# Issuing the copies of the high key words from ScalarE's DMA queue in a gated cross-attention block

### Which function is being tuned?

```python
Q = _linear(query, Wq, bq); K = _linear(key, Wk, bk); V = _linear(value, Wv, bv)   # 512 -> 512, 16 heads
qk = jnp.einsum('bhqd,bhkd->bhqk', Q, K)
scores = qk / math.sqrt(dk)
mean_sim, max_sim = scores.mean(axis=(-2, -1)), scores.max(axis=-1).mean(axis=-1)
probs = jax.nn.softmax(scores, axis=-1)
entropy_proxy = jnp.var(probs, axis=-1, ddof=1).mean(axis=-1)
hidden = gelu(_linear(feats, w1, b1)); hidden = gelu(_linear(hidden, w2, b2))
t = jnp.exp(jnp.clip(_linear(hidden, w3, b3), LOG_T_MIN, LOG_T_MAX))[..., None]
attn = jax.nn.softmax(qk / (2.0 * t), axis=-1)
x = x + tanh(g_xattn) * _linear(attn @ V, Wo, bo)
x = x + tanh(g_ffn) * ffn(_layernorm(x))
```

### What was edited?

In batches 1 to 7 the two copies of a unit's high words are issued by ACT, on its own queue, right behind the activation that writes them (for units 4 and 6 behind the exponentials that come next). ACT waits first until the slot in `k4` is free, then for its own activation. SP still issues the low copies, with the waits that it had. Batch 0 stays as it was.

```diff
@@ SP, stack_keys
                 sp.wait_ge(k_hi_done, KU * b + u + 1)
-                for r in (0, 2):
-                    sp.dma_start(f32(k4[r::4, k_slot(b, g), :, halves[n]]), f32(kh[:, s, halves[n]])).then_inc(k4_in[s], 16)
+                if b == 0:
+                    for r in (0, 2):
+                        sp.dma_start(f32(k4[r::4, k_slot(b, g), :, halves[n]]), f32(kh[:, s, halves[n]])).then_inc(k4_in[s], 16)
                 sp.wait_ge(k_lo_done, KU * b + u + 1)
@@ ACT
+            def stack_high(b, u):
+
+                g, n = K_UNITS[u]
+                s = (4 * b + g) % 2
+                i = b - 1
+                if u >= 4:
+                    act.wait_ge(st_ready, NST * i + (KT if u < 6 else 2 * KT))
+                elif i:
+                    act.wait_ge(st_ready, NST * i)
+                else:
+                    act.wait_ge(rows_set, 2)
+                act.wait_ge(k_hi_done, KU * b + u + 1)
+                for r in (0, 2):
+                    act.dma_start(f32(k4[r::4, k_slot(b, g), :, halves[n]]), f32(kh[:, s, halves[n]])).then_inc(k4_in[s], 16)
@@ ACT, the steady loop
                 key_high(b, 0)
+                stack_high(b, 0)
                 key_high(b, 1)
+                stack_high(b, 1)
                 gelu(i, 0)
                 key_high(b, 2)
+                stack_high(b, 2)
                 gelu(i, 1)
                 key_high(b, 3)
+                stack_high(b, 3)
                 inverse_t(i)
...
                 key_high(b, 4)
                 pair(i, 1)
                 pair(i, 2)
+                stack_high(b, 4)
                 exp1(b, 4)
                 exp1(b, 5)
                 key_high(b, 5)
+                stack_high(b, 5)
                 pair(i, 3)
                 exp1(b, 6)
                 key_high(b, 6)
                 pair(i, 4)
                 pair(i, 5)
+                stack_high(b, 6)
                 exp1(b, 7)
                 exp1(b, 8)
                 key_high(b, 7)
+                stack_high(b, 7)
                 pair(i, 6)
```

### Where does the old version spend its time?

How to read it: one execution, slowest core, us unless ns; L and a number is a source line. 1 busy time by engine, 2 the same in 40 slices (tenths; PEclk the granted TensorE clock), 3 DMA queues, 4 the chain that set the end, 5 groups by cost and what they waited for, 6 DMA issues and landing times.

```text
span 810.9 us, 12926 instructions
## 1 busy us (share of the span) xinstructions
PE 645.5 (80%) x4902; PEld 543.7 (67%) x4902; DVE 512.8 (63%) x1001; ACT 393.3 (49%) x684; POOL 346.1 (43%) x335
## 2 busy tenths in 40 slices
PE   0726876999799799899879899989855768788187
PEld 0726754898698698688769779869733557778044
DVE  7932349487377467657647738848647663356885
ACT  0245434465366356455546536637632663686200
POOL 9500081058158338426606905815654534354000
PEclk9967885999999999999999989999976876889579
DMA  9588621531621711522333162152550011010002
GB/s 244 189 295 221 175 103 37 208 112 33 213 85 39 234 56 57 183 89 83 104 142 111 36 210 103 41 192 84 219 150 31 4 50 53 5 48 0 0 1 82
DMA packets 51169, 87.57 MB, mean 108 GB/s; under 512 B 14943, under 2 KB 42719, under 8 KB 49059
## 3 DMA queue, kind: packets, MB, share of 16 engines
q1 hardware_dynamic: 43076, 73.02, 27.5%
q10 hardware_dynamic: 8030, 13.72, 5.3%
HBM read 41.35 MB, written 4.92 MB: 57 GB/s over the span
## 4 chain that ended last, share of the span: by engine, by line
PE 58%; DVE 16%; DMA 9%; ACT 7%; POOL 4%; issue 2%; SPq 2%; ACTq 1%; POOLq 0%; DVEq 0%
PE psum L562 32%; PE psum L663 9%; PE psum L648 6%; PE psum L680 5%; DMA k<-kl 5%; PE psum L890 4%; DMA w_seen<-in_f_w 2%; DMA x<-in_x 2%; SPq L332 2%; DVE tok_scale L1493 2%; POOL e_sum L445 2%; DVE e_stats L1231 1%; DVE neg_max L1225 1%; ACT conv L1185 1%; PE psum L856 1%
## 5 line engine op out<-in xcount | busy, mean ns | idle before, releaser
L1225 DVE TENSOR_REDUCE neg_max<-psum 100x1 f32<-100x722 f32 x128 | 113.9, 891 | 85.1 <-PE psum L648 84.9
L445 POOL TENSOR_TENSOR e_sum<-e_sum,e 128x400 f32<-128x400 f32 (+1 forms) x128 | 134.2, 1048 | 74.2 <-ACT e L994 67.9
L982 ACT ACTIVATE e<-psum,neg_max 100x722 f32<-100x722 f32 x128 | 110.2, 862 | 104.7 <-DVE neg_max L1225 97.9
L1231 DVE BATCH_NORM_STATS2 e_stats<-e 100x6 f32<-100x361 f32 x256 | 123.4, 524 | 4.8 <-ACT e L982 4.7
L445 POOL TENSOR_TENSOR e_sum<-e 128x400 f32<-128x400 f32 x32 | 33.8, 1056 | 191.9 <-ACT e L994 174.0
L562 PE MATMUL psum<-ctx_lo,wk_hi 128*128 128x360 f32 (+1 forms) x256 | 90.0, 352 | 24.3 <-POOL ctx_lo L422 24.3
L663 PEld LDWEIGHTS psum<-qs,k 128*128 128x128 f32 (+1 forms) x768 | 96.9, 191 | 8.2 <-ACT e L994 6.8
L994 ACT ACTIVATE e<-psum 128x400 f32<-128x400 f32 x192 | 87.0, 502 | 27.5 <-PE psum L663 24.7
L663 PE MATMUL psum<-qs,k 128*128 128x100 f32 (+1 forms) x768 | 94.8, 268 | 5.8 <-ACT e L994 5.8
L648 PE MATMUL psum<-k,q 128*100 128x362 f32 (+1 forms) x256 | 75.4, 378 | 30.2 <-DMA k<-kl 17.8
L562 PE MATMUL psum<-ctx_hi,wk_hi 128*128 128x360 f32 (+1 forms) x256 | 87.2, 341 | 0.0
(11 more groups left out here) (178 smaller groups left out, 1180.5 us busy)
## 6 DMA issues: line engine op xcount, KB each, us to landing
k<-kh SPq DMA_DIRECT2D x64, 181.0 KB, 3.5
ctx_raw<-in_ctx_t SPq DMA_DIRECT2D x8, 1444.0 KB, 7.8
k<-kh SPq DMA_DIRECT2D x64, 180.0 KB, 3.2
w_seen<-in_f_w ACTq DMA_DIRECT2D x16, 512.0 KB, 4.6
k<-kl SPq DMA_DIRECT2D x32, 181.0 KB, 4.8
k<-kl SPq DMA_DIRECT2D x32, 180.0 KB, 3.7
q<-q_parts SPq DMA_DIRECT2D x24, 200.0 KB, 2.9
qs<-q_soft_hl ACTq DMA_DIRECT2D x24, 200.0 KB, 2.8
```

What stands on the lines that cost most here:

```text
L445: pool.tensor_tensor(acc, e2[0:n, (v - 1) % NE, :] if kt == 1 else acc, e2[0:n, v % NE, :], ALU.add).then_inc(e2_added, 1)
L982: nc.scalar.activation(e1[:, h % 2, :], scores_of(h % 2), ACT.Exp, bias=neg_max[:, stat_col(h) : stat_col(h) + 1]).then_inc(e1_ready, 1)
L1225: dve.tensor_reduce(neg_max[:, s : s + 1], scores_of(h % 2), AX.X, ALU.max, negate=True).then_inc(max_done, 1)
L1231: last = dve.bn_stats(e_stats[:, h, n, :], e1[:, h % 2, HALF * n : HALF * (n + 1)])
```

### What were the times without the change?

| | |
|---|---|
| median of three runs | 812.0 us (807.19 to 816.26) |
| profiled execution, its own time / span | 812.71 us / 810.9 us |
| PE (matmul) busy | 645.5 us, 80% of the span |
| DVE busy | 512.8 us, 63% |
| ACT busy | 393.3 us, 49% |
| POOL busy | 346.1 us, 43% |
| queue q1 (issued by SP) | 43,076 packets, 73.02 MB, 27.5% of 16 engines' span |
| queue q10 | 8,030 packets, 13.72 MB, 5.3% |
| chain that ended last | PE 58%, DVE 16%, DMA 9%, ACT 7%, POOL 4% |

### Did it help?

New time over old: 0.989, so faster.

| | before | after |
|---|---|---|
| median | 810.9 us (12 runs, 806.1 to 816.3) | 802.9 us (12 runs, 797.0 to 805.8) |
| ratio to before, 95% interval | | 0.989 (0.986 to 0.992) |
| profiled execution, its own time / span | 812.7 / 810.9 us | 799.5 / 797.7 us |

The kernel became 1.1% faster, 8.0 us by the medians. The profiled execution of after is one of the quicker ones, so the two traces stand 13.2 us apart.

The account below looks back on a forecast made before the run. Steady batches were taken as TensorE-bound, with 17.8 us of waits on stacked copies at batch starts. About 10 us gained, 2 through the clock, 3 lost between heads: 9 us, 803 us from 812; range 795 to 815 us.

Parts of the forecast that it names:

- The main cause: Batch start: four copies, 0.72 MB, issued before the context load leave the busy stretch; the wait shown shrinks 2 to 3 us.
- the second reason: Batch start: the low copy of the third unit no longer queues behind two issues for its own unit; no separate size.
- What ACT pays at the start of a batch: Gelu and table load each slip by up to 1.5 us; TensorE's transpose before the first scores waits about 1 us.
- The clock: After the stall at batch start, granted clock 0.54 from 412 to 415 us; part of this shrinks, 2 us come back.
- Between the heads: Mid-batch, most of ACT's 1.5 us of issues per unit fits its about 2 us idle between heads; 3 us lost.
- The way to the slower side: ACT's issues delay exponentials before next scores, 0.5 us for 56 units, 28 us: 830 us; slower by over 1%, chance 0.12.

### Why was the prediction right?

The forecast was 803 us, the measured median 802.9 us. The main cause was right, copies taken out of the stretch in which the DMA engines are full; the second reason given for the gain was no gain, and some of the terms came out near their size for other reasons. That the times agree to 0.1 us is in part luck: 9 us were forecast to be gained on a kernel of 812.0 us, and by twelve runs each 8.0 us were gained on 810.9.

**What the gain is.** Before, the first score matmul of each batch waited for copies that ran with full DMA engines behind a 1.4 MB load, 17.8 us in seven batches. It was forecast that four copies, issued before the load, would relieve that stretch. That is the main cause, and it is shown: with all copies left on SP and only those of units 0 and 1 put ahead of the load, the kernel took 795.6 us (ratio 0.980, 0.976 to 0.983), and with just the four high copies of units 0 and 1 issued early by ACT, 794.1 (0.981, 0.975 to 0.986); with ACT issuing all high copies but those of units 0 and 1, it took 813.4 us against 811.95 of the kernel before (ratio 1.002, 0.999 to 1.005). Forecast was a wait shorter by 2 to 3 us in the batch at 399 us of the kernel before. There it went from 4.3 to 1.6 us, and over the seven batches from 17.8 to 2.1 us, 2.2 us a batch. Not all of that is gain, as TensorE comes to the scores later: from a batch's first small matmul to its first scores the seven batches took 75.3 us instead of 80.1.

**The second reason was no source of gain.** The forecast also counted on unit 2's low copy no longer queueing behind two issues of its own unit. With parallel issue alone, ACT issuing the high copies of units 2 to 7 behind the load, that copy was issued 1.2 to 2.2 us earlier in six of the seven batches and landed up to 1.0 us later; TensorE was without work for 18.6 us at the batches' starts, against 17.8. The Trainium skill, page "DMA: Bandwidth & Descriptors", section "Issuing engines are not separate DMA queues", says that DMAs started from several engines run on the same 16 DMA engines and that this saves only the time of initiating them. The landings and the 813.4 us agree: the saved time of issue was spent in the full DMA engines.

**What ACT pays at the start of a batch.** Forecast: about 1 us a batch, 7 in all. Measured: the stretch from a batch's first small matmul to its transpose grew by 11.7 us in seven batches, 60.5 to 72.2. Of that 5.8 us are TensorE's own work at a lower clock, and 5.9 are waiting, 0.8 us a batch. The place was right, behind the activations of the temperature network: with only the issues of units 0 and 1 on ACT the waiting in that stretch was 1.3 us, with those of units 0 to 3 it was 7.0, and TensorE's wait for the scaled maxima, 4.9 us with the whole change, was there in the second (4.6 us) and gone in the first. An issue took 0.62 us by the median of 112, not the 0.75 taken from three others.

**The clock.** Forecast: 2 us come back, since the slow stretch after the stall shrinks. The slow stretch after the stall did go: in the traces 7.3 us of busy time came back behind the first scores. But more slow stretches came up ahead of the scores, in the projections, in four batches against two, and took 5.1 us at the batches' starts. In the batch at 269 us the granted clock of the start was 1.00 before and 0.84 after, that of the rest 0.97 and 1.00. The net of 2.2 us matches the forecast by luck; in the second trace of the whole change it was 1.0 us.

**Between the heads.** Forecast: 3 us lost, with ACT idle for about 2 us between heads. Before, ACT was without work for 154.7 us of the 378.5 between first scores and next batch, 1.4 us for each of 112 heads (its few DMA issues there count as without work). TensorE's time without work there rose by 1.4 us in one trace of the whole change and by 1.8 in the other; with ACT's issues for units 4 to 7 given back to SP the kernel took 797.6 us, about 5 us less than the whole change. The term had the right order; its size isn't settled by these runs.

**The sum.** In the loop 9.8 us of idle time at the batches' starts, 2.2 through the clock, less 1.4 between heads: 10.6 us in the traces, for a forecast of 10, 2 and 3, which is 9. The way to the slower side, exponentials held up by 0.5 us for each unit, 28 us, didn't happen: 1.4 to 1.8 us of TensorE's idle time stand in its place.

**What the forecast left lying.** The change gets half of what its own idea offers. The early start alone gave about 16 us (795.6 us against 811.95 before, 794.1 against 809.9), by SP in another order or by ACT's first four issues only. With the other twelve issues a batch on ACT as well, the kernel took 802.2 us on the chip on which it took 794.1 without them.

### What carries over to other kernels?

When a matmul waits for small copies while the DMA engines are full, look first at what stands ahead of them and at whether the engines were idle just before: the same queue in another order gained about 16 us, and the second queue with its early copies 8. The earlier issue by a second engine was worth nothing here, since the copy landed no sooner; read the landings and not the length of the wait, which also shrinks when the waiting engine is late. Move an issue to a compute engine only where that engine waits anyway; at 0.6 us each, twelve such issues a batch took back half of the gain here. And when a large load is pushed back, check which copies it will meet there: with the load put behind the copies of units 0 to 3, TensorE waited 10.9 us in six batches for the copies that came next.

### What did the runs show of the hardware?

- A DMA issue costs ACT as much as SP: median 0.62 us on ACT (112 issues of `kh`, 0.54 to 1.40 us) and 0.60 us on SP before (128 issues). The Trainium skill, page "DMA: Bandwidth & Descriptors", section "Issuing engines are not separate DMA queues", calls the time of initiating a DMA usually small beside the DMA itself. Here it is 0.62 us against 2.3 to 2.5 us to landing, and as ACT's own time it wasn't small.
- The same copies landed later under load: a median of 2.3 to 2.5 us over all high copies of after, but 5.8 us for those of units 2 and 3 that ACT issued behind the load in the batch at 270 us with units 0 and 1 left on SP.
- The granted clock of TensorE was low somewhere in most steady batches, in changing places: in six of seven before (behind the stall in five, in the projections ahead of the first scores in two), in four of seven in the trace of after, all ahead of the scores (the end of the last batch, 0.92 in both, left aside). Such a stretch cost about 1.5 us (8.2 to 9.7 us for the same matmuls up to the transpose, at a granted clock of 1.00 and of 0.82), and 2.8 us in the one that had 0.72. With the load put last it stayed at 1.00 in six of the seven starts. What decides it stays open here.
